# Attention loop of a fused block: maxima and reciprocals in PSUM, and a new order of small steps on PE, GpSimd, DVE and ACT

**Profile.** How to read it: one execution, slowest core, us unless ns; L and a number is a source line. 1 busy time by engine, 2 the same in 40 slices (tenths; PEclk the granted TensorE clock), 3 DMA queues, 4 the chain that set the end, 5 groups by cost and what they waited for, 6 DMA issues and landing times. The chain is left out here.

```text
span 954.9 us, 26833 instructions
## 1 busy us (share of the span) xinstructions
PE 721.1 (76%) x9768; PEld 620.1 (65%) x9769; DVE 639.7 (67%) x1645; ACT 467.4 (49%) x720; POOL 358.1 (38%) x324
## 2 busy tenths in 40 slices
PE   1388764788888887442359999999999999999920
PEld 1255533677777776342149898989898989898920
DVE  5489985878787878677956565656565656454547
ACT  0577752777777777352234444444444444333300
POOL 0222202777777777240023333333333333333210
PEclk7599996999999999555569999999999999999975
DMA  9668873333333331122467511111111111111049
GB/s 301 227 221 299 299 246 96 84 79 80 77 80 76 80 77 42 45 89 79 143 207 269 173 44 44 44 40 46 38 49 42 44 39 45 40 48 43 25 164 363
DMA packets 124576, 108.00 MB, mean 113 GB/s; under 512 B 57741, under 2 KB 112015, under 8 KB 124528
## 3 DMA queue, kind: packets, MB, share of 16 engines
q1 hardware_dynamic: 117712, 89.68, 30.3%
q0 software_dynamic: 6816, 17.71, 5.9%
HBM read 77.73 MB, written 30.54 MB: 113 GB/s over the span
## 5 line engine op out<-in xcount | busy, mean ns | idle before, releaser
L1457 ACT ACTIVATE phase_region<-bank,zero,s_pre 128x512 f32<-128x512 f32 x142 | 110.4, 777 | 224.7 <-PE bank L1391 224.7
L1391 PE MATMUL bank<-phase_region,expert_weights 128*128 128x128 f16 x3408 | 205.4, 220 | 1.9 <-ACT phase_region L1449 1.9
L1413 PE MATMUL bank<-expert_weights,phase_region 128*128 x1704 | 205.4, 279 | 0.2
L1391 PEld LDWEIGHTS bank<-phase_region,expert_weights 128*128 x3408 | 199.2, 98 | 4.3 <-issue 2.4
L1413 PEld LDWEIGHTS bank<-expert_weights,phase_region 128*128 128x128 f16 x1704 | 167.0, 100 | 23.3 <-issue 0.8
L1343 POOL DMA_INDIRECT expert_out<-beside_region,attn_weights x71 | 71.9, 1013 | 269.7 <-DVE beside_region L1468 258.2
L721 POOL TENSOR_TENSOR phase_region<-phase_region 128x1024 f16<-128x1024 f32 x64 | 136.0, 2126 | 8.2 <-ACT phase_region L830 7.2
L1482 DVE TENSOR_SCALAR phase_region<-phase_region,s_hid 128x512 f16<-128x512 f32 x142 | 69.1, 487 | 91.5 <-ACT phase_region L1457 91.2
L753 DVE TENSOR_REDUCE beside_region<-bank 128x8 f32<-128x512 f32 x128 | 83.9, 658 | 48.1 <-PE bank L847 48.1
L1484 DVE SCALAR_TENSOR_TENSOR phase_region<-phase_region,s_hid 128x512 f16<-128x512 f32 x142 | 106.7, 751 | 5.1
L811 ACT ACTIVATE phase_region<-bank,pbias,s_attn 128x512 f32<-128x512 f32 x128 | 96.9, 758 | 0.3 <-POOL phase_region L721 0.3
(11 more groups left out here) (181 smaller groups left out, 1041.2 us busy)
## 6 DMA issues: line engine op xcount, KB each, us to landing
expert_weights<-in_L_ffn_w_dram SPq DMA_DIRECT2D x32, 1024.0 KB, 6.2
qk_split<-beside_region SPq DMA_DIRECT2D x64, 128.0 KB
phase_region<-qk_split SPq DMA_DIRECT2D x64, 128.0 KB, 2.4
expert_weights<-expert_out SPq DMA_DIRECT2D x8, 1024.0 KB, 13.1
v_split<-beside_region SPq DMA_DIRECT2D x8, 544.0 KB, 4.4
beside_region<-v_split SPq DMA_DIRECT2D x64, 68.0 KB, 2.3
expert_weights<-in_ctx_dram SPq DMA_DIRECT2D x4, 1024.0 KB, 10.5
residual<-in_x_dram SPq DMA_DIRECT2D x4, 1024.0 KB, 11.8
```

The source lines that it names most:

```text
L1391: last = nc.tensor.matmul(psb[tile.par * NQ + q][:, (f % SQ) * SLOTS:(f % SQ + 1) * SLOTS], w1_tile(e, a, c, f), xT[:, tile.par, 2 * s + c ...
L1413: last = nc.tensor.matmul(psb[4 + tile.par][:, 0:E], hid[:, tile.par, s, f, :], w2_tile(e, a, f), start=(n == 0), stop=(n == len(OUTPUT_TE ...
L1457: nc.scalar.activation(gel[:, q], psb[tile.par * NQ + q][:, :], ACT.Gelu, bias=zero1[:, :], scale=s_pre[:, :]).then_inc(gel_done, 1)
```

**Starting point.**

- time, median of 3 runs: 958.49 us (956.2 to 959.0)
- the profiled execution: 956.64 us
- its span: 954.9 us
- PE, DVE, ACT, POOL busy over the span: 76%, 67%, 49%, 38%
- 260 to 320 us (inside the attention loop): PE, DVE, ACT, POOL busy: 51.70, 45.98, 46.58, 44.74 us of 60
- the same stretch, granted clock of PE: 1.00
- ACT L811, exponential of 128x512, x128: 758 ns each
- ACT L830, cast of 128x1024, x64: 1057 ns each
- POOL L721, subtraction of 128x1024, x64: 2126 ns each
- POOL L718, sum of 128x128: 459 ns each

**Reference program.**

```python
x = x + _L0_xattn_ref(_layernorm(x), ctx_1024, ctx_1024, Wq, Wk, Wv, Wo)   # 16 heads of 16
x = x + _L0_ffn_ref(_layernorm(x), gate_w, w1, w2)                         # 8 experts, top 2, gelu
```

```python
scores = jnp.einsum('bhpqd,bhpkd->bhpqk', qg, kg) * scale
attn = jax.nn.softmax(scores, axis=-1)
ob = jnp.einsum('bhpqk,bhpkd->bhpqd', attn, vg)
acc = jax.ops.segment_sum(ob.transpose(2, 0, 1, 3, 4), rows, num_segments=nb)
```

**Change tried.** The maxima (`mxu`) move from SBUF to columns 64 to 79 of the PSUM bank that also takes the transposed maxima, with one buffer in place of two; the first maximum of a unit therefore waits until the transposed maxima of the unit before have been copied. The first result of the reciprocal goes to spare columns of the PSUM bank of the attention output. The weighted output `otmp` gets two buffers. On PE the transpose of the maxima is issued before the next unit's scores. On GpSimd the subtraction is issued before the sum. On DVE the split of the maxima is issued ahead of, and between, the steps of the norm. On ACT both exponentials are issued before the copy of the maxima.

```diff
--- before.py
+++ after.py
@@ -604,14 +604,15 @@
         ph = carve(2 * 2 * UW, F16).rearrange("p (u s n) -> p u s n", u=2, s=2)
         VA = [beside(2 * 2 * H * VW, F16).rearrange("p (s k n) -> p s k n", s=2, k=2) for _ in range(2)]
         sel = beside(HH * P, F16).rearrange("p (h n) -> p h n", h=HH)
-        mxu = beside(2 * 2 * HH, F32).rearrange("p (u n) -> p u n", u=2)
         negm = beside(2 * 4 * HH, F16).rearrange("p (u n) -> p u n", u=2)
         mT = beside(2 * P, F16).rearrange("p (u n) -> p u n", u=2)
         rec = beside(2 * 2 * HH, F32).rearrange("p (u n) -> p u n", u=2)
         ob = beside(2 * E, F32).rearrange("p (j n) -> p j n", j=2)
         oT = beside(2 * EC * P, F16).rearrange("p (s c n) -> p s c n", s=2, c=EC)
-        otmp = beside(2 * HH * D, F32)
+        otmp = [beside(2 * HH * D, F32) for _ in range(2)]
         S0, ST0, PO, OT, MI = 0, 2, 4, 6, 7
+        mxu = psb[MI][:, P // 2:P // 2 + 2 * HH]
+        POW = HH * 2 * VW
         (ld_s0, ld_s1, ld_s2, ld_s3, ld_v0, ld_v1, zeroed, qk_zeroed, sel_set, sel_done, scores, max_done, negm_done, m_T, m_copied, scoresT,
          exp_done, p_hi, p_split, pv_done, normed, o_T, o_hi, o_split, o_proj, x1_done, dchain, weighed) = sems(
             "ld_s0", "ld_s1", "ld_s2", "ld_s3", "ld_v0", "ld_v1", "zeroed", "qk_zeroed", "sel_set", "sel_done", "scores", "max_done", "negm_done",
@@ -709,17 +710,17 @@
 
                 def body(un):
                     pr, done = un.next(-1), un.next(-3)
+                    if pr.exists():
+                        pool.wait_ge(p_hi, pr.u + 1)
+                        nc.gpsimd.tensor_tensor(ph[:, pr.h, 1], prob[pr.h], ph[:, pr.h, 0], ALU.subtract)\
+                            .then_inc(p_split, 1)
                     if done.exists():
                         pool.wait_ge(weighed, done.u + 1)
                         if done.o >= 4:
                             pool.wait_ge(o_T, done.b - 1)
-                        t = otmp.rearrange("p (h k d) -> p h k d", h=HH, k=2)
+                        t = otmp[done.h].rearrange("p (h k d) -> p h k d", h=HH, k=2)
                         o = ob[:, done.j, done.h * HH * D:(done.h + 1) * HH * D].rearrange("p (h d) -> p h d", d=D)
                         nc.gpsimd.tensor_tensor(o, t[:, :, 0, :], t[:, :, 1, :], ALU.add).then_inc(normed, 1)
-                    if pr.exists():
-                        pool.wait_ge(p_hi, pr.u + 1)
-                        nc.gpsimd.tensor_tensor(ph[:, pr.h, 1], prob[pr.h], ph[:, pr.h, 0], ALU.subtract)\
-                            .then_inc(p_split, 1)
 
                 units(pool, body)
 
@@ -733,24 +734,27 @@
                     u, h = un.u, un.h
                     po = psb[PO + h][:, 0:HH * 2 * VW].rearrange("p (h k v) -> p h k v", h=HH, k=2)
                     r = rec[:, h, :].rearrange("p (h k) -> p h k", k=2)
-                    t = otmp.rearrange("p (h k d) -> p h k d", h=HH, k=2)
+                    t = otmp[h].rearrange("p (h k d) -> p h k d", h=HH, k=2)
+                    inv = psb[PO + h][:, POW:POW + 2 * HH].rearrange("p (h k) -> p h k", k=2)
                     if step == 0:
                         dve.wait_ge(pv_done, u + 1)
-                        nc.vector.reciprocal(r, po[:, :, :, D]).then_inc(dchain, 1)
+                        nc.vector.reciprocal(inv, po[:, :, :, D]).then_inc(dchain, 1)
                     elif step == 1:
                         dve.wait_ge(dchain, u * 2 + 1)
-                        nc.vector.tensor_tensor(r, r, wcoef[:, :].unsqueeze(1).broadcast_to([P, HH, 2]), ALU.mult)\
+                        nc.vector.tensor_tensor(r, inv, wcoef[:, :].unsqueeze(1).broadcast_to([P, HH, 2]), ALU.mult)\
                             .then_inc(dchain, 1)
                     else:
                         dve.wait_ge(dchain, u * 2 + 2)
-                        if un.o >= 1:
-                            dve.wait_ge(normed, u)
+                        if un.o >= 2:
+                            dve.wait_ge(normed, u - 1)
                         nc.vector.tensor_tensor(t, po[:, :, :, 0:D], r.unsqueeze(3).broadcast_to([P, HH, 2, D]),
                                                 ALU.mult).then_inc(weighed, 1)
 
                 def maximum(un, n):
                     dve.wait_ge(scores, un.u * 2 + (n + 1))
-                    nc.vector.tensor_reduce(mxu[:, un.h, n * HH:(n + 1) * HH],
+                    if n == 0 and un.o >= 1:
+                        dve.wait_ge(m_copied, un.u)
+                    nc.vector.tensor_reduce(mxu[:, n * HH:(n + 1) * HH],
                                             psb[S0 + n][:, :].rearrange("p (g k) -> p g k", k=BLK), AX.X, ALU.max)\
                         .then_inc(max_done, 1)
 
@@ -764,22 +768,22 @@
                         norm(done, 0)
                     if nx.exists():
                         maximum(nx, 1)
-                    if done.exists():
-                        norm(done, 1)
                     if nx.exists():
                         u, h = nx.u, nx.h
                         dve.wait_ge(max_done, u * 2 + 2)
                         if nx.o >= 2:
                             dve.wait_ge(m_T, u - 1)
-                        nc.vector.tensor_scalar(negm[:, h, 0:2 * HH], mxu[:, h, :], -1.0 / MSC, None, ALU.mult)\
+                        nc.vector.tensor_scalar(negm[:, h, 0:2 * HH], mxu, -1.0 / MSC, None, ALU.mult)\
+                            .then_inc(negm_done, 1)
+                    if done.exists():
+                        norm(done, 1)
+                    if nx.exists():
+                        dve.wait_ge(negm_done, u * 2 + 1)
+                        nc.vector.scalar_tensor_tensor(negm[:, h, 2 * HH:4 * HH], mxu, -1.0 / MSC,
+                                                       negm[:, h, 0:2 * HH], ALU.mult, ALU.subtract)\
                             .then_inc(negm_done, 1)
                     if done.exists():
                         norm(done, 2)
-                    if nx.exists():
-                        dve.wait_ge(negm_done, u * 2 + 1)
-                        nc.vector.scalar_tensor_tensor(negm[:, h, 2 * HH:4 * HH], mxu[:, h, :], -1.0 / MSC,
-                                                       negm[:, h, 0:2 * HH], ALU.mult, ALU.subtract)\
-                            .then_inc(negm_done, 1)
                     x_of, ob_of = un.next(-8), un.next(-6)
                     if un.h == 0 and x_of.exists():
                         dve.wait_ge(o_proj, x_of.b + 1)
@@ -815,6 +819,7 @@
                     pr = un.next(-1)
                     if pr.exists():
                         exps(pr, 0)
+                        exps(pr, 1)
                     if un.exists():
                         u, h = un.u, un.h
                         act.wait_ge(m_T, u + 1)
@@ -823,7 +828,6 @@
                         nc.scalar.activation(mT[0:4 * HH, h, :], psb[MI][0:4 * HH, 0:P // 2].bitcast(F16),
                                              ACT.Copy).then_inc(m_copied, 1)
                     if pr.exists():
-                        exps(pr, 1)
                         act.wait_ge(exp_done, pr.u * 2 + 2)
                         if pr.o >= 2:
                             act.wait_ge(pv_done, pr.u - 1)
@@ -837,6 +841,13 @@
 
                 def body(un):
                     nx, done = un.next(1), un.next(-2)
+                    if un.exists():
+                        u, h = un.u, un.h
+                        pe.wait_ge(negm_done, u * 2 + 2)
+                        if un.o >= 1:
+                            pe.wait_ge(m_copied, u)
+                        nc.tensor.transpose(psb[MI][0:4 * HH, 0:P // 2].bitcast(F16), negm[:, h, :], identh[:, :])\
+                            .then_inc(m_T, 1)
                     if nx.exists():
                         pe.wait_ge(ld_s[nx.r], nx.turn * 48 + 48)
                         for hd in range(HH):
@@ -850,12 +861,6 @@
                                 last.then_inc(scores, 1)
                     if un.exists():
                         u, h = un.u, un.h
-                        pe.wait_ge(negm_done, u * 2 + 2)
-                        if un.o >= 1:
-                            pe.wait_ge(m_copied, u)
-                        nc.tensor.transpose(psb[MI][0:4 * HH, 0:P // 2].bitcast(F16), negm[:, h, :], identh[:, :])\
-                            .then_inc(m_T, 1)
-                    if un.exists():
                         pe.wait_ge(m_copied, u + 1)
                         for hd in range(HH):
                             head = h * HH + hd
```

**Outcome.** Change in run time: -3.1%.

The changed kernel takes 929.27 us (median of 4 runs, 926.19 to 930.01) against 958.75 us before (4 runs). The ratio is 0.9686, 95% interval 0.9652 to 0.9721: 3.1% faster. The profiled spans are 924.5 and 954.9 us, 30.4 us apart, and nearly all of that lies in the attention loop: from the first to the last of the 64 subtractions on GpSimd it is 348.8 - 166.3 = 182.5 us, before 379.5 - 166.9 = 212.6 us. That is 5.79 us a pair of units (182.5 / 31.5) against 6.75.

A forecast was written before the change was run, and what follows sets the result against it. Queue order, not durations, was taken to bound the attention loop: a late transpose on PE held ACT. Pairs going from 6.78 to about 6.05 us save 23 us over 32 pairs, some 3 given back: 938 us, range 928 to 952.

The forecast's parts named there:

- The copy of the maxima waits for a transpose that stands behind the next scores: ACT idles 1.16 us once a pair for transposed maxima, which PE runs after the next unit's scores (0.61 us).
- GpSimd needs 2.12 plus 0.46 us a unit and is below all this: GpSimd in the attention loop: 2.12 plus 0.46 us of work a unit, claimed too little to set the pace.
- A pair falls from 6.78 to about 6.05 us, 23 us in all, less 3 for filling and draining: Attention loop: 6.78 to about 6.05 us a pair; 32 pairs save 23 us, some 3 lost in filling and draining.
- a ring on DVE: DVE: 3.20 us in the output-work unit, 1.94 plus 0.17 in the other, about 0.7 besides; 6.0 us a pair.
- The 2.11: DVE, unit without output work: 1.94 plus 0.17 us from the first maximum to the low half.
- The added wait, maxima only after the copy, as the way to slower: DVE's first maximum waits for the previous copy, putting maxima, transpose, copy and exponential in series: 974 us; slower, chance 0.08.
- The 7.3 us a pair: Pair time of the slower case: about 2.6 plus 0.76, and 1.26 of output work in one of two units.

**Why the range held and the reason was incomplete.**

**Main cause.** Two rings ran through the loop of the kernel before at nearly the same pace; a ring is a chain of waits that comes back to its own start one pair of units later. The first held the late transpose of the maxima (PE order) and the copy that parted the exponentials (ACT order), 6.78 us a pair. The second ran through GpSimd: its 2.13 us subtraction stood in the queue behind a sum that waits for DVE's weighting, the weighting stood behind DVE's maxima of a later unit, these waited for scores, and PE ran those behind the value products that need a subtraction. It would have allowed about 6.66 us (an estimate from the starts in the trace), and the kernel with only the ACT order changed ran pairs of just 6.66 us. Lifting one ring leaves the other: with the PE and ACT orders alone the kernel took 964.9 us, with everything but those two 956.5 us, against 958 before. Both lifted give 929.3 us. With the sum put first again on GpSimd, in the otherwise changed kernel, it took 972.8 us.

**What the placement in PSUM is for.** Once the subtraction starts as soon as its data is there, it runs across DVE's small steps on the maxima. With maxima and reciprocals in SBUF and all orders changed, the kernel took 1003.9 us, since DVE's first split on 16 columns lasted 1.39 us in the median, until the subtraction ended; in the changed kernel the two splits and the product with the reciprocals last at most 176 ns. So the placement makes no instruction of the undisturbed kind shorter (the maxima went from 658 to 667 ns a reduction), but without it the order on GpSimd is of no use: the kernel is 74.7 us above the changed one. The Trainium skill, page "SBUF — State Buffer", section "Who interferes with whom", says that VectorE and GpSimd share one pair of ports as an exclusive lock, held for a whole instruction, and that a two-port `tensor_scalar` or an instruction with two SBUF inputs takes part in it. The durations in the trace of the kernel before agree, with 1.62 us for a `tensor_scalar` and 2.06 us for an instruction with two SBUF inputs. Whether the maxima or the reciprocals alone would have to move was not run apart, nor were the order on DVE and the second buffer of the weighted output.

**The copy of the maxima waits for a transpose that stands behind the next scores: right, as one of two holds.** The wait was 1.16 us and is 0.72 to 0.84, now behind both exponentials in place of one. Undoing only the PE order cost 12.7 us (941.9 for 929.3).

**GpSimd needs 2.12 plus 0.46 us a unit and is below all this: wrong, and the step that failed.** The sum of durations is right, 2.54 us a unit where GpSimd ran without waiting, but durations do not bound an engine whose queue holds a long instruction behind a wait. The transpose first on PE alone, for which this reasoning gave about 935 us, took 964.0 us: the value products waited 26.5 us for subtractions, 4.7 before. The transpose also makes the ring through GpSimd longer, from about 6.66 to 6.92 us a pair, since the scores in it now come behind the transpose. The prediction gave the GpSimd order and the two placements no part in the sum, and the runs show that order, and the placements together, to be as necessary as what it did count.

**A pair falls from 6.78 to about 6.05 us, 23 us in all, less 3 for filling and draining: near on the pair, by two errors that cancelled, and too small for the loop.** The 6.05 us came from a ring on DVE of 3.20 us from first maximum to first maximum, 2.11 to the low half, and 0.7 for transpose, copy and signals. The pair from 302 to 308 us has 3.49, 1.81 and 0.77, together 6.07. The 2.11 was read from the old order, with the 0.42 us weighting ahead of the low half, though the change moves it behind; why the first step was 3.49 us there is open. This pair is also one of the longest: in the middle of the loop the mean of four is 5.92 us for 6.82. From the first to the last subtraction a pair takes 5.79 us for 6.75, since the first units run at GpSimd's own 2.54 us (the first output products on PE start at 182.08), the last pairs take 5.76, and nothing was given back at the ends. That is 212.6 - 182.5 = 30.1 us in the loop, 29.5 us in the time. The predicted 938 us, with a range of 928 to 952, held 929.3 near its lower edge. That the range held is partly luck: the sum priced two of the orders, and the gain could be had only with two more parts that it left out.

**The added wait, maxima only after the copy, as the way to slower: it did not come.** DVE waits 13.7 us in the loop for that copy, and 30.1 us less in all ahead of its maxima. The longest ring is the one through DVE's output work and PE's output products, nearly tied. The 7.3 us a pair named for this way are also not what its terms add up to: 2.6 plus 0.76 for each of two units, and 1.26 of output work, are 7.98 us.

**What to carry to other kernels.**

Before pricing a reordering, write down each in-order queue with its waits, not only its sum of durations: a long instruction behind a short one that waits for another engine is a ring of its own, and a second ring at nearly the same pace swallows the gain from cutting the first. When a GpSimd instruction is freed to run earlier, look at what DVE will be doing meanwhile, and consider keeping small DVE operands in PSUM where they would meet it. And a part of a change that seems to gain nothing may be what allows the other parts: take parts off the finished kernel as well as putting them on the old one.

**What the runs showed of the hardware.**

- A DVE instruction can stand still for a GpSimd instruction while the profile shows it as busy. A split of 16 columns with a median of 174 ns (L774 of the kernel before) took 1.62 us once, and 1.39 us in the median in the kernel with all orders changed and maxima and reciprocals in SBUF; in each case shown it ended within 0.06 us of the end of the subtraction.
- This was seen on an instruction with one SBUF input and an SBUF output, and on one with two SBUF inputs (2.06 us). The product with the reciprocals, with two SBUF inputs as well, took up to 1.91 us in the kernel before and 201 ns in the median; one of 0.65 us there ended 0.03 us after a subtraction (178.82 for 178.79). With maxima and reciprocals in PSUM none of the three was longer than 176 ns, though GpSimd was busy for more of the time, 134.34 us for 117.01 in the 155 us from 190 to 345 us.
- Moving the maxima's destination from SBUF to PSUM cost DVE 9 ns on 658.
